# Two of four full blocks of layer 1 as three single passes over split products, with other leads, loads and a last tile summed by VectorE

**Profile.** The page is one execution under the profiler, slowest core; times in us unless marked ns, Lnnn a source line. Parts: engine busy times, 40 slices in busy tenths (PEclk is TensorE's granted clock), DMA queues, the critical chain, the costliest instruction groups (busy, mean ns, idle before and its releaser), DMA issues.

```text
span 248.7 us, 3885 instructions; the slowest of 8 cores (245.0 to 248.7 us)
## 1 busy us (share of the span) xinstructions
PE 235.8 (95%) x1020; PEld 180.8 (73%) x1020; DVE 188.5 (76%) x591; ACT 176.6 (71%) x607; POOL 164.3 (66%) x177
## 2 busy tenths in 40 slices
PE   7798899999997999899997999899998999999996
PEld 7676775777775778676765778676886778888875
DVE  0489984898599767996699758996699639698921
ACT  2369773967897669966886569966896589986701
POOL 5337265689939986669959974777638562968830
PEclk9999999999999999999999999999999999999998
DMA  3690197569494458894594558964425431655000
GB/s 84 183 227 10 35 189 193 105 146 281 96 256 89 90 108 155 225 284 93 92 272 85 93 105 170 245 116 86 87 42 107 93 71 30 124 106 109 0 3 0
DMA packets 13672, 30.36 MB, mean 122 GB/s; under 512 B 2273, under 2 KB 4354, under 8 KB 13650
## 3 DMA queue, kind: packets, MB, share of 16 engines
q0 software_dynamic: 5344, 16.26, 35.8%
q1 hardware_dynamic: 8306, 13.86, 19.7%
HBM read 13.59 MB, written 0.79 MB: 58 GB/s over the span
## 4 chain that ended last, share of the span: by engine, by line
PE 52%; DVE 21%; issue 10%; ACT 7%; POOL 5%; DMA 4%; POOLq 1%; DVEq 0%
DVE prod L800 15%; PE mix L970 12%; PE mix L972 11%; PE mix L971 11%; PE layer_ps L949 8%; ACT prod L624 6%; DVE pairs L749 2%; DMA land<-in_table,idx 2%; DMA prod<-prod 2%; PE layer_ps L941 2%; PE mix L1012 1%; POOL part L551 1%; PE layer_ps L931 1%; DVE cur_lo L775 1%; PE layer_ps L921 1%
## 5 line engine op out<-in xcount | busy, mean ns | idle before, releaser
L624 ACT ACTIVATE prod<-mix,x 128x128 f32<-128x128 f32 x420 | 116.9, 384 | 33.8 <-PE mix L972 32.7
L970 PE MATMUL mix<-w_hi,cur_hi 128*128 128x512 f32 x256 | 113.6, 444 | 5.9 <-DVE prod L800 5.5
L800 DVE SCALAR_TENSOR_TENSOR prod<-mix,x,prod 128x128 f32<-128x128 f32 x348 | 95.9, 341 | 30.0 <-PE mix L972 15.8
L971 PE MATMUL mix<-w_lo,cur_hi 128*128 128x512 f32 x256 | 100.2, 392 | 0.0
L972 PE MATMUL mix<-w_hi,cur_lo 128*128 128x512 f32 x256 | 100.2, 392 | 0.0
L970 PEld LDWEIGHTS mix<-w_hi,cur_hi 128*128 128x128 f32 x256 | 48.1, 188 | 26.3 <-DVE prod L800 11.4
L971 PEld LDWEIGHTS mix<-w_lo,cur_hi 128*128 128x128 f32 x256 | 48.2, 188 | 15.1 <-issue 6.7
L542 POOL DMA_DIRECT2D prod<-prod x30 | 27.9, 930 | 46.1 <-DVE prod L800 38.6
L972 PEld LDWEIGHTS mix<-w_hi,cur_lo 128*128 128x128 f32 x256 | 48.0, 188 | 10.5
L551 POOL TENSOR_TENSOR part<-prod 128x512 f32<-128x512 f32 x30 | 47.9, 1595 | 3.8 <-DMA prod<-prod 3.8
L624 ACT ACTIVATE prod<-mix,x_twice 128x128 f32<-128x128 f32 x140 | 38.9, 394 | 9.7 <-PE mix L972 9.0
(11 more groups left out here) (79 smaller groups left out, 126.0 us busy)
## 6 DMA issues: line engine op xcount, KB each, us to landing
prod<-prod POOLq DMA_DIRECT2D x30, 512.0 KB, 4.9
window<-fields_scratch SPq DMA_DIRECT2D x24, 256.0 KB, 5.9
prod<-in_w SPq DMA_DIRECT2D x4, 512.0 KB, 5.5
base<-fields_scratch SPq DMA_DIRECT2D x6, 256.0 KB, 3.7
top<-in_top SPq DMA_DIRECT2D x2, 512.0 KB, 8.1
fields_scratch<-land SPq DMA_DIRECT2D x12, 64.0 KB
base_last<-fields_scratch SPq DMA_DIRECT2D x9, 64.0 KB, 3.9
window_last<-fields_scratch SPq DMA_DIRECT2D x9, 64.0 KB, 3.3
```

What stands on the lines that cost most here:

```text
L624: op = nc.scalar.activation(prod[:, tile % PROD_TILES, i, cols], mix[(n * STEPS + s) % MIX_BANKS][:, cols], ACT.Copy, scale=scale_of(n, j, h))
L800: nc.vector.scalar_tensor_tensor(so_far, mix[(n * STEPS + s) % MIX_BANKS][:, cols], scale_of(n, j, h), so_far, ALU.mult, ALU.add).then_inc ...
L970: nc.tensor.matmul(bank[:], hi, w1_hi[:, cols], start=True, stop=False)
L971: nc.tensor.matmul(bank[:], hi, w1_lo[:, cols], start=False, stop=False)
```

**Starting point.**

- median of 3 runs: 250.85 us (250.8 to 251.56)
- the profiled execution's own time: 250.88 us
- its span on the slowest core: 248.7 us (cores: 245.0 to 248.7)
- PE busy: 235.8 us, 95%
- DVE busy: 188.5 us, 76%
- ACT busy: 176.6 us, 71%
- POOL busy: 164.3 us, 66%
- chain that ended last: PE 52%, DVE 21%, issue 10%, ACT 7%, POOL 5%, DMA 4%
- products of pairs (L749): 24 of them, 27.7 us, 1154 ns each

**Task.**

```python
e = jnp.stack([tbl_f[ids[:, f]] for f in range(32)], axis=1)      # (1024, 32, 32)
prev = e
for W in (filter_0, filter_1):                                     # 128 units each
    z = jnp.einsum('bhd,bmd->bhmd', e, prev)                       # products of all pairs
    z = z.reshape(b, h * m, d)
    prev = relu(jnp.einsum('bpd,pn->bnd', z, W[0]))
    outs.append(prev)
z = jnp.sum(jnp.concatenate(outs, axis=1), axis=-1)
h = jnp.concatenate([z, dense_ctx], axis=1)
h = jnp.maximum(h @ W_top1 + b_top1, 0.0)
h = jnp.maximum(h @ W_top2 + b_top2, 0.0)
y = h @ W_top3
```

**Patch.** From slab 2 on, blocks 2 and 3 of the four full blocks of layer 1 are computed with three float32r matmuls, on products and filter split into a rounded part and the rest: ScalarE rounds (`round_pairs`), VectorE subtracts (`split_pairs`), both into one buffer per block. Filter 0's two blocks are split once (`round_w0`, `low_w0`). The leads of the products, and of the last block, are other ones. The fold of filter 0 moves from VectorE to GpSimd; all four pieces of filter 1 are requested after the gathers of the first half slab (the first one was requested before); the rounding and the low part of steps 6 and 7 of filter 1 move into the first steps. The first tile has five A steps where it had four, and 38 warm-up transposes stand where 48 did. In the last tile VectorE adds three ScalarE products, where GpSimd added two of them and TensorE summed the third; TensorE's begin of an MLP chunk moves ahead of the last accumulation.

```diff
-FIRST_ROLES = ["ADADADAD"] * 3 + ["ADADAADA"]
+FIRST_ROLES = ["ADADAADA", "ADADADAD", "ADADADAD", "ADADAADA"]
-LAST_ADDS = 1
+SPLIT = 2
+WHOLE = FULL - SPLIT
 LEAD = {
-    "pairs": [50, 46, 42, 38, 34], "last high": [31], "last low": [29],
+    "pairs": [60, 54, 48, 42, 36], "high": [46, 40], "lows": [44, 38], "last high": [29], "last low": [26],
     "layer 1": [26, 23, 20, 17, 15], "finish": [12], "low": [11], "sum": [-7],
...
-    EARLY: LEAD | {"pairs": [42, 39, 36, 33, 29], "last high": [27], "last low": [25],
+    EARLY: LEAD | {"pairs": [42, 39, 36, 33, 29], "high": [35, 32], "lows": [33, 30], "last high": [27], "last low": [25],
+    EARLY + 1: LEAD | {"pairs": [50, 46, 42, 38], "high": [41, 37], "lows": [39, 35], "multiply": [], ...},
...
-WARM_UP = 48
+WARM_UP = 38
-W1_HIGH = [2, 4, 6]
-W1_LOW = [2, 4]
+W1_HIGH = [0, 2, 6]
+W1_HIGH_AT = {0: 6, 2: 7}
+W1_LOW = [2, 4, 6]
+W1_LOW_AT = {1: [6, 7]}
...
             sp.wait_ge(ids_loaded, 16)
-            read_w1(0)
             sp.dma_start(folds[:], folds_in).then_inc(fold_loaded, 16)
             sp.dma_start(tails[:], tails_in).then_inc(fold_loaded, 16)
             sp.wait_ge(gathered_half[0], 16 * HALF_GATHERS)
-            read_w1(1)
+            read_w1(0)
             sp.wait_ge(gathered_half[1], 16 * HALF_GATHERS)
-            for i in range(2, W1_PIECES):
+            for i in range(1, W1_PIECES):
                 read_w1(i)
...
+            pool.wait_ge(fold_loaded, 16 * 2)
+            nc.gpsimd.tensor_tensor(w0[:, 0:FULL, :], folds[:, 0, :, :], folds[:, 1, :, :], ALU.add).then_inc(w0_ready, 1)
             pool.wait_ge(multiplied, CHUNKS)
...
+            def round_pairs(n, i):
+                act.wait_ge(pairs_ready, pairs_before(n) + WHOLE + i + 1)
+                if i == 0:
+                    wait(act, layer1_done, cur1_before(n) if n > EARLY else 0)
+                nc.scalar.activation(pairs_hi[:, i, :], pairs[:, n % 2, WHOLE + i, :], ACT.Copy).then_inc(pairs_high, 1)
...
+            def split_pairs(n, i):
+                dve.wait_ge(pairs_high, (n - EARLY) * SPLIT + i + 1)
+                if i == 0:
+                    wait(dve, layer1_done, cur1_before(n) if n > EARLY else 0)
+                nc.vector.tensor_tensor(pairs_lo[:, i, :], pairs[:, n % 2, WHOLE + i, :], pairs_hi[:, i, :].bitcast(F32),
+                                        ALU.subtract).then_inc(pairs_low, 1)
...
             def fold_last():
                 added = part[:, LAST_TILE % 2, :]
-                dve.wait_ge(sums_done, sums_before(LAST_TILE) + LAST_ADDS)
+                mine = [prod[:, LAST_TILE % PROD_TILES, a, :] for a in range(len(a_steps(LAST_TILE)))]
+                dve.wait_ge(folds_done, 2 * (LAST_TILE - 2) + 1)
+                dve.wait_ge(prods_done, prods_before(ALL_TILES))
+                for i, more in enumerate(mine[2:]):
+                    if i > 0:
+                        dve.wait_ge(last_added, i)
+                    nc.vector.tensor_tensor(added, mine[1] if i == 0 else added, more, ALU.add).then_inc(last_added, 1)
+                dve.wait_ge(last_added, len(mine) - 2)
...
-                if t < FULL:
+                if WHOLE <= t < FULL:
+                    i = t - WHOLE
+                    pe.wait_ge(pairs_low, (n - EARLY) * SPLIT + i + 1)
+                    nc.tensor.matmul(layer1_ps[:], w0_hi[:, i, :], pairs_hi[:, i, :], start=False, stop=False)
+                    nc.tensor.matmul(layer1_ps[:], w0_lo[:, i, :], pairs_hi[:, i, :], start=False, stop=False)
+                    nc.tensor.matmul(layer1_ps[:], w0_hi[:, i, :], pairs_lo[:, i, :], start=False, stop=False)
+                elif t < FULL:
                     pe.wait_ge(pairs_ready, pairs_before(n) + t + 1)
                     nc.tensor.matmul(layer1_ps[:], filter0(t), pairs[:, n % 2, t, :], start=(t == 0), stop=False)
...
             def sum_last_tile():
-                slots = [*range(LAST_ADDS + 2, products), 0]
-                for i in slots:
...
+                total = layer1_ps[:, 0:UNITS]
+                for u in range(GROUP):
+                    pe.wait_ge(macs_done, macs_before(ALL_TILES) - GROUP + u + 1)
+                    nc.tensor.matmul(total, ident[:], prod[:, LAST_TILE % PROD_TILES, 0, u * UNITS:(u + 1) * UNITS],
+                                     start=(u == 0), stop=False)
+                begin_mlp1(range(begun[1], begun[2]))
                 pe.wait_ge(last_folded, 2)
```

More of the change, by code:

```diff
@@ L110 @@
                "transpose": [24, 22, 20, 18, 16], "layer 1": [14, 13, 12, 11, 10], "finish": [7], "low": [6],
-               "sum": [-17], "pairs": [], "last high": [], "last low": []},
-    EARLY: LEAD | {"pairs": [42, 39, 36, 33, 29], "last high": [27], "last low": [25],
+               "sum": [-17], "pairs": [], "high": [], "lows": [], "last high": [], "last low": []},
+    EARLY: LEAD | {"pairs": [42, 39, 36, 33, 29], "high": [35, 32], "lows": [33, 30], "last high": [27], "last low": [25],
                    "multiply": [], "copy": [], "transpose": []},
+    EARLY + 1: LEAD | {"pairs": [50, 46, 42, 38], "high": [41, 37], "lows": [39, 35], "multiply": [], "copy": [], "transpose": []},
 }
@@ L272, in build_program @@
         pairs = sb("pairs", [P, 2, CHUNKS, COLS])
+        pairs_hi = sb("pairs_hi", [P, SPLIT, COLS], F32R)
+        pairs_lo = sb("pairs_lo", [P, SPLIT, COLS], F32R)
         pairs_last = sb("pairs_last", [BLOCK_K, COLS], F32R)
@@ L280, in build_program @@
         w0_last = sb("w0_last", [BLOCK_K, TWO, UNITS], F32R)
+        w0_hi = sb("w0_hi", [P, SPLIT, UNITS], F32R)
+        w0_lo = sb("w0_lo", [P, SPLIT, UNITS], F32R)
         cur1 = sb("cur1", [P, COLS])
@@ L343, in build_program @@
         pairs_ready = sem("pairs_ready")
+        pairs_high = sem("pairs_high")
+        pairs_low = sem("pairs_low")
         last_high = sem("last_high")
@@ L355, in build_program @@
         folds_done = sem("folds_done")
+        last_added = sem("last_added")
         last_folded = sem("last_folded")
@@ L565, in add_up_last @@
                     fold(BY_DMA, i)
-                for i in range(LAST_ADDS):
-                    add_product(LAST_TILE, i)
             nc.gpsimd.memset(ident[:], 0.0).then_inc(ident_steps, 1)
@@ L607, in round_w0 @@
                 act.wait_ge(w0_ready, 3)
-                nc.scalar.activation(w0_last[:], w0[0:BLOCK_K, FULL:, :], ACT.Copy).then_inc(w0_high, 1)
+                nc.scalar.activation(w0_last[:], w0[0:BLOCK_K, FULL:, :], ACT.Copy)
+                nc.scalar.activation(w0_hi[:], w0[:, WHOLE:FULL, :], ACT.Copy).then_inc(w0_high, 1)
             def multiply(n, s):
@@ L666, in _ @@
             finish_first(HALVES - 1)
-            for k in range(W1_HIGH[HALVES], TILE_STEPS):
-                round_w1(k)
             for n in range(SLABS):
@@ L672, in _ @@
                         multiply(n, s)
+                    if n * STEPS + s in W1_HIGH_AT:
+                        round_w1(W1_HIGH_AT[s])
                     if n * STEPS + s == W0_HIGH_AT:
@@ L676, in _ @@
                         copy_pairs(later, 0, t)
+                    for later, i in due(n * STEPS + s, "high"):
+                        round_pairs(later, i)
                     for later, _ in due(n * STEPS + s, "last high"):
@@ L705, in low_w0 @@
                 dve.wait_ge(w0_high, 1)
+                nc.vector.tensor_tensor(w0_lo[:], w0[:, WHOLE:FULL, :], w0_hi[:].bitcast(F32), ALU.subtract)
                 low = slice(2 * FIELDS, 3 * FIELDS)
@@ L846, in _ @@
             dve.wait_ge(fold_loaded, 16 * 2)
-            nc.vector.tensor_tensor(w0[:, 0:FULL, :], folds[:, 0, :, :], folds[:, 1, :, :], ALU.add).then_inc(w0_ready, 1)
             nc.vector.tensor_tensor(w0_tail[:], tails[:, 0, :], tails[:, 1, :], ALU.add).then_inc(w0_ready, 1)
@@ L857, in _ @@
             split_first(1)
-            for k in range(W1_LOW[1], TILE_STEPS):
+            for k in range(W1_LOW[1], W1_LOW[2]):
                 low_w1(k)
@@ L865, in _ @@
                         multiply_add(n, s)
+                    for late in W1_LOW_AT.get(n * STEPS + s, []):
+                        low_w1(late)
                     if k == ADD_AT and tile >= ADD_LAG:
@@ L881, in _ @@
                         multiply_pairs(later, i)
+                    for later, i in due(n * STEPS + s, "lows"):
+                        split_pairs(later, i)
                     for later, _ in due(n * STEPS + s, "last low"):
@@ L1021, in sum_last_tile @@
             def sum_last_tile():
-                products, total = len(a_steps(LAST_TILE)), layer1_ps[:, 0:UNITS]
-                slots = [*range(LAST_ADDS + 2, products), 0]
-                for i in slots:
[L1026 to L1032, removed]
+                total = layer1_ps[:, 0:UNITS]
[4 more added lines that the diff above has]
+                begin_mlp1(range(begun[1], begun[2]))
                 pe.wait_ge(last_folded, 2)
@@ L1043, in _ @@
             sum_last_tile()
-            begin_mlp1(range(begun[1], begun[2]))
```

**Estimate beforehand.** TensorE, busy 95% of the span, was taken to bound the kernel where the change acts. 250.85 - 2.4 (passes) + 1.8 (waits) - 0.9 (start) - 0.5 (end) = 248.85 us; predicted 248.8, range 246.4 to 251.9 us.

**Outcome.** New time over old: 1.0082, so slower.

| | before | changed |
|---|---|---|
| median | 250.85 us | 252.68 us (251.86 to 254.43, 13 runs) |
| ratio | | 1.0082, 95% interval 1.0062 to 1.0102 |
| profiled execution | 250.88 us | 253.2 us |
| spans of its cores | 245.0 to 248.7 us | 247.9 to 251.4 us |

The changed kernel is slower by 0.8%, about 2.0 us. (A few executions in which one die ran at a lower clock are left out of all ratios.)

The account below looks back on a forecast made before the run.

Parts of the forecast that it names:

- The gain of the passes: Layer 1, slabs 2 to 7: twelve blocks as three single passes cost 0.68 us, not 0.88, giving TensorE back 2.4 us.
- The price on VectorE: Twelve added subtractions, with twelve ScalarE roundings: 0.3 us of new waits charged for each slab, 1.8 us in all.
- The strongest way to slower: Every added subtraction meets a GpSimd add, six banks fall short, each slab pays another 0.81 us: 253.7 us; slower 0.22.
- The start: Kernel start: two filter 1 subtractions move behind VectorE's first product and filter 0's fold leaves VectorE, 0.9 us less.
- The end: Last tile: GpSimd's 1.26 us addition leaves the chain and VectorE's two additions come in earlier, about 0.5 us less.

**Why the prediction was wrong.**

The main cause of the slower time (252.68 against 250.85 us, ratio 1.0082) is two separate losses, of about 2.6 and 2.0 us, that outweigh the gain of the single passes. The first is a jam on VectorE and ScalarE at the border of slabs 1 and 2: moving only slab 3's two roundings and two subtractions 5 to 9 steps later, with all their work kept, brought the ratio to 0.9979. The second is the new start: with the start of before alone put back it was 1.0001. Ratios here are to the kernel before on the same chip, 250.48 us there. With both undone the kernel took 249.35 us beside 250.48, ratio 0.9928 (0.9902 to 0.9955), faster than before. In the two traces, on the mean of the cores, the parts are 2.5 us gained by the passes, 3.8 lost at the jam and just ahead of it, 1.0 gained in shorter waits behind it, 1.6 lost at the start and 0.7 at the end: 2.6 us slower.

**The gain of the passes: right.** The forecast was that a block of three single passes costs 0.68 us where the float32 one costs 0.88, 2.4 us for twelve. Two steps around a block stood 1.56 us apart before and 1.36 after. In the two traces the changed cores win 0.39 to 0.43 us for the two blocks of a slab wherever nothing else differs, about 2.5 us for the six slabs.

**The price on VectorE: the step that failed most.** The forecast spread it evenly, 0.3 us of new waits in each of six slabs, 1.8 us. In the traces slabs 2 to 6, from step 6 of slab 2 on, show no new waits; they even lose 1.0 us of old ones in slabs 3 and 4. One place, steps 24 of slab 1 to 6 of slab 2, pays 3.8 us on the mean of the cores. The first 1.0 us of it is also paid with slab 3's rounding and subtraction left out, and its cause stays open; the other 2.8 us are the jam. Slabs 2 and 3 had the tightest leads: each rounding one step behind its product, each subtraction two behind the rounding. Slab 2's cost nothing at their place, from step 28 of slab 0 on; slabs 4 to 7 had two steps in place of one before each rounding, and paid nothing either. Slab 3's fell where VectorE also had slab 2's split result, the next products and GpSimd's adds to pass. There VectorE ran a subtraction of 1.66 us and a product of 1.75 us in a row, each beside a GpSimd add of 1.5 to 1.6 us; ScalarE, which works in order, stood 3.41 us before a rounding with its scalings behind it; all six banks stayed full, and TensorE stopped for 2.62 us. The strongest way to slower named that mechanism, and the forecast put it in every slab or none. The 12 subtractions took 0.68 us at least, 0.69 at the median and 2.4 at most, so the mean of 1.33 us is made by the five that meet GpSimd's adds of 128x512. The Trainium skill, "GPSIMD Engine Reference", section "Specifications", says that GpSimd's SBUF interfaces are shared with VectorE and contend with its instructions of two SBUF inputs; the trace agrees for the large adds, 0.68 us alone and 1.66 us beside one. Beside GpSimd's shorter folds, of 128x256 and less, VectorE's products and subtractions stayed at 0.68 us at the median.

**The clock: left out of the sum.** After that stop the granted clock fell to 0.50, the 1.2 GHz level, for 3.4 us, in five of eight cores; single passes stood 0.43 us apart there, and 0.23 us elsewhere. That is 1.7 us for such a core, or about 1.1 of the 3.8 us. Before waited 1.4 us at the same place, and its clock stayed. Over all compared executions a core of before spent 1.4 us at half clock, a changed one 5.6, and with slab 3's leads moved 2.3 (each worked out as 2 x (1 - mean clock) x span); half of such time is lost. So of the 2.6 us that the later leads brought back, (5.6 - 2.3) / 2 = 1.7 us, an estimate for the mean core, go with the clock. The Trainium skill, "TensorE: Matmul & The Clock Gate", section "What's actually happening", has two states, 2.4 GHz while TensorE is busy and 1.2 GHz after idleness; the trace agrees on the levels, at grants of 1.00 and 0.50, and at the jam on the idle time before the fall. At the end of the kernel the grant fell too, after a stretch in which TensorE was modelled as busy 4.74 of 5.60 us.

**The start: wrong in sign.** The forecast took 0.9 us off. The first step did come 1.1 us earlier on the mean. Two of before's cores ran at half clock just ahead of it; among cores at full clock it came 0.6 us earlier. The first gathers landed 1.4 us earlier, since filter 1 was requested behind them: with its old order put back alone the first step was 0.45 us later among such cores. But the fold of filter 0, which the forecast counted as work that leaves VectorE, took GpSimd 1.27 us beside VectorE's first operations on the gathered columns, and those took up to 3.3 us where they had taken 1.53, so the first transposes started only 0.3 us earlier. The forecast also counted ScalarE's roundings and VectorE's subtractions as if their data were there. ScalarE waited 1.70 and 1.22 us for pieces of filter 1 in the slowest core, TensorE then 1.78 and 0.59, and steps 2 to 6 lost 1.7 us. The pieces landed at different times: slab 0 took 30.7 us in every core before, 31.9 to 34.8 after. With the old order of the requests alone those waits were gone, and at step 12 the cores at full clock were 1.1 us earlier. Another 1.0 us was lost between steps 6 and 12, where a copy of ScalarE stood behind the scalings of two steps in a row. That the new role of step 7 is its cause is argued from the two timelines, not tried alone. In the mean of the cores the start costs 1.6 us, among cores at full clock 2.1; undone, the slowest core's time fell by 2.0.

**The end: the gain was too large, and the clock took it back.** The forecast took 0.5 us off. From the last step to the end the cores need 12.5 us instead of 12.7 at full clock, but six of eight ran 3.4 us of it at half clock and took 13.9 to 14.1; the mean of the cores lost 0.7 us there. With the last tile of before put back none of eight did. In the other kernels with the new last tile two to six of eight did, so this count moves with more than the last tile. With the last tile of before the ratio was 1.0066 (1.0049 to 1.0083), not clearly below 1.0082, so what this part costs the slowest core stays open.

**What to carry to other kernels.**

Price added work on a nearly full engine where it stands, not by the slab: lay it on the timeline beside the neighbour that shares its memory path, and ask how many long operations can stand in a row before the buffers between the engines are full. Work handed from one in-order engine to another and back (product, rounding, subtraction) is exposed where it stands close together, since a late product stops everything behind the rounding. One step between the hands cost nothing in slab 2 and 2.8 us in slab 3, so look at what else the engines have to do there. Work taken off a busy engine can still cost it time: the fold that went to GpSimd slowed VectorE's next operations by up to 1.8 us. Count a stop of TensorE with the slow clock that may follow it. And when a load is moved behind another one, price who waits for it on every core: the slowest core pays the worst landing, not the mean.

**What the runs showed of the hardware.**

- A stop of 2.6 us in TensorE's work was followed by half the granted clock in five of eight cores of the changed kernel, and in 22 of 32 cores over the four kernels that have this stop. A stop of 1.4 us at the same place was followed by it in none of before's eight, and in none of 32 over four kernels.
- At the end the clock fell in the slowest core although TensorE was modelled as busy 4.74 of the 5.60 us before it. It fell there in 29 of 48 cores with the new last tile, and in 1 of 16 where TensorE summed a third product.
- Three float32r passes cost 0.68 us where one float32 matmul of the same size costs 0.88.
- A VectorE subtraction of 128x512 took 0.68 us alone and 1.66 to 2.44 us when it met GpSimd's adds of 128x512.
